# Self-attention with routed experts on one core: an earlier place for the expert tiles, weights asked for further ahead, and small moves between engines

## What was changed

ScalarE squares the keys into the products of distance 0, and VectorE multiplies distances 1 to 8 alone; the reduction waits for both. The mirroring of scores stands ahead of the row copy (`outputs`) on ScalarE. The counts `base` are written as integers, so that one conversion per chunk is left out. TensorE's `ranks` stands one place earlier. `START` goes from 4 to 2, `LEAD` from 3 to 11, and GpSimd waits for the landing of the tile two before instead of one before.

```diff
@@ -47,8 +47,8 @@
     OFFSET = E * (E - 1) // 2
     W = F + 2
     NX, NB, NY = 24, 7, 8
-    LEAD, AHEAD = 3, 67
-    PLACES, START = 8, 4
+    LEAD, AHEAD = 11, 67
+    PLACES, START = 8, 2
     P = 3
     FILL = 12
     DEMOD_EPS, LN_EPS = 1e-8, 1e-12
@@ -134,7 +134,7 @@
         at2, at3 = sb("at2", [128, J, E]), sb("at3", [128, TOP, J, E])
         row_x = sb("row_x", [128, C, TOP, J], i32)
         region = sb("region", [128, E])
-        base = sb("base", [128, C, E])
+        base = sb("base", [128, C, E], i32)
         ended = sb("ended", [128, E], i32)
         tiled = sb("tiled", [128, E], i32)
         full = sb("full", [128, LISTS + 1, E], i32)
@@ -205,7 +205,7 @@
 
         names = ["heads_in", "small_in", "norm_in", "b2_in", "b2_kept", "b2_placed", "w2_in", "filled", "fill_set", "one_set",
                  "const0", "const1", "squared", "b2_split", "style_ps", "style_ready", "dsum_ps", "std_ready",
-                 "demod_ready", "xT_ready", "kT_ps", "kT_ready", "k_ps", "kk_ready", "s_ready", "dup_ready", "sf_ready",
+                 "demod_ready", "xT_ready", "kT_ps", "kT_ready", "k_ps", "kk_ready", "own_ready", "s_ready", "dup_ready", "sf_ready",
                  "dif_ready", "prob_ready", "av_ready", "o_ps", "oT_ready", "z_ps", "zT_ready", "zt_ps", "z_ready",
                  "lg_ps", "gap_ready", "th_ready", "picked_ready", "rank_ps", "placed", "aimed", "weighed",
                  "slots_ready", "xg_ps", "xgT_ready", "h_ps", "h_ready", "y_ps", "y_ready",
@@ -368,8 +368,8 @@
                         for m in range(LATE - NY, LATE):
                             pool.wait_ge(y_out[m % NY], 16 * (m // NY + 1))
                         pool.sem_inc(s["y_landed"], LATE)
-                    elif n > LATE:
-                        confirm(n - 1)
+                    elif n > LATE + 1:
+                        confirm(n - 2)
 
                 def confirm(n):
 
@@ -394,6 +394,7 @@
                     for j in range(J):
                         scatter(C - 1, t, j)
                 places(C, 4, LAST + 1 - C * PLACES)
+                confirm(K - 2)
                 confirm(K - 1)
 
             @block.scalar
@@ -430,6 +431,8 @@
                         act.wait_ge(s["av_ready"], (c - 1) * J)
                     A.copy(kk[:, c % 2], tiles(pX).unsqueeze(2).broadcast_to([128, J, 2, F])
                            ).then_inc(s["kk_ready"], 1)
+                    act.wait_ge(s["kk_ready"], c + 1)
+                    A.activation(prod[:, :, 0], kk[:, c % 2, :, 0], ACT.Square).then_inc(s["own_ready"], 1)
 
                 def mirror(c):
                     act.wait_ge(s["s_ready"], c + 1)
@@ -516,10 +519,10 @@
                     if c + 3 < C:
                         load_tokens(c + 3)
                     places(c, 1, 2)
-                    if c:
-                        outputs(c - 1)
                     if c < C:
                         mirror(c)
+                    if c:
+                        outputs(c - 1)
                     places(c, 2, 3)
                     if c:
                         route(c - 1)
@@ -581,17 +584,18 @@
 
                 rsqrt(demod[:, :, :], dsum[:, :, :], dtmp[:, :, :], style2[:, :, :]).then_inc(s["demod_ready"], 1)
 
-                def window(half, j0, nj, dist):
+                def window(half, j0, nj, dist, r0=0):
 
                     whole = kk[:, :, :, :, :]
-                    return bass.AP(tensor=whole.tensor, offset=kk[:, half, j0].offset,
+                    return bass.AP(tensor=whole.tensor, offset=kk[:, half, j0].offset + r0 * D,
                                    ap=[list(whole.ap[0]), [2 * F, nj], [D, dist], [1, F]])
 
                 def scores(c):
 
                     dve.wait_ge(s["kk_ready"], c + 1)
-                    link(V.tensor_tensor(out=prod[:, :, :, :], in0=tiles(pX).unsqueeze(2).broadcast_to([128, J, R, F]),
-                                         in1=window(c % 2, 0, J, R), op=ALU.mult))
+                    link(V.tensor_tensor(out=prod[:, :, 1:R], in0=tiles(pX).unsqueeze(2).broadcast_to([128, J, R - 1, F]),
+                                         in1=window(c % 2, 0, J, R - 1, 1), op=ALU.mult))
+                    dve.wait_ge(s["own_ready"], c + 1)
                     V.tensor_reduce(out=SF[:, :, 0, :, 0:R].rearrange("p j h s -> p j s h"),
                                     in_=prod[:, :, :, :].rearrange("p j r (h d) -> p j r h d", d=D), axis=AX.X,
                                     op=ALU.add).then_inc(s["s_ready"], 1)
@@ -678,8 +682,7 @@
 
                 def complete(c):
 
-                    link(V.tensor_scalar(out=ended[:, :], in0=base[:, c], scalar1=0.0, scalar2=None, op0=ALU.add))
-                    link(V.tensor_scalar(out=full[:, c + 1], in0=ended[:, :], scalar1=7, scalar2=None,
+                    link(V.tensor_scalar(out=full[:, c + 1], in0=base[:, c], scalar1=7, scalar2=None,
                                          op0=ALU.logical_shift_right))
 
                 def complete_last():
@@ -955,10 +958,10 @@
                     places(c, 1, 2)
                     if c:
                         outputs(c - 1)
-                    places(c, 2, 4)
+                    places(c, 2, 3)
                     if c:
                         ranks(c - 1)
-                    places(c, 4, 5)
+                    places(c, 3, 5)
                     if c + 1 < C:
                         project(c + 1)
                     places(c, 5, 7)
```

More of the change, by code:

```diff
@@ L518, in _ @@
                     places(c, 1, 2)
+                    if c < C:
+                        mirror(c)
                     if c:
                         outputs(c - 1)
-                    if c < C:
-                        mirror(c)
                     places(c, 2, 3)
```

## The program it belongs to

```python
kx = modulated_linear(x, s, k_aff_w, k_aff_b, k_w, k_b).reshape(B, N, H, D)
scores = jnp.einsum('bnhd,bnjd->bnhj', kx, kx) / math.sqrt(D)
A = jax.nn.softmax(scores, axis=-1)
out = jnp.einsum('bnhj,bnjd->bnhd', A, kx).reshape(B, N, F)
z = modulated_linear(out, s, o_aff_w, o_aff_b, o_w, o_b).reshape(-1, F)
topk_vals, topk_idx = jax.lax.top_k(z @ Wr.T + br, 2)
topk_w = jax.nn.softmax(topk_vals, axis=-1)
out = 0
for e in range(8):
    cw = jnp.sum(topk_w * (topk_idx == e), axis=-1)
    out = out + cw[:, None] * (gelu(z @ W1[e].T + b1[e]) @ W2[e].T + b2[e])
return x + layernorm(out + z) * ln_w + ln_b
```

## The kernel as it stood

| | before |
|---|---|
| time, median of 3 runs | 357.35 us (355.82 to 358.47) |
| profiled execution: time / span | 356.81 us / 355.0 us |
| VectorE busy | 273.6 us (77%) |
| TensorE busy, matmuls | 262.4 us (74%) |
| ScalarE busy | 220.5 us (62%) |
| GpSimd busy | 166.2 us (47%) |
| DMA | 62.86 MB, mean 177 GB/s |
| chain that ended last, by engine | PE 39%, DVE 31%, ACT 11%, issue 8%, DMA 7%, SPq 2%, POOL 2% |

### Its profile

One profiled execution on the slowest core, in us unless ns is written; L12 is line 12 of the kernel. 1 busy time (PEld: TensorE's weight loads), 2 busy tenths in 40 slices (PEclk: granted clock), 3 DMA queues, 4 the chain that ended last, 5 costly groups with the idle time before them and its releaser, 6 DMA issues.

```text
span 355.0 us, 7151 instructions
## 1 busy us (share of the span) xinstructions
PE 262.4 (74%) x2028; PEld 236.1 (66%) x2028; DVE 273.6 (77%) x484; ACT 220.5 (62%) x649; POOL 166.2 (47%) x168
## 2 busy tenths in 40 slices
PE   3222932856775898899799889879999799959900
PEld 2002820944754798798699879769998799958600
DVE  2688999999999999999899899988169000039796
ACT  3433243055347859968986994994687377744791
POOL 6000005803821873784587378368657745423500
PEclk9999975695596999999999999999999899996975
DMA  6999998020147228416624731841684776895215
GB/s 222 402 422 416 414 417 371 30 70 15 37 112 204 73 79 228 127 39 155 183 70 120 192 92 48 215 127 51 166 209 152 199 198 171 206 343 203 65 59 177
DMA packets 35215, 62.86 MB, mean 177 GB/s; under 512 B 5389, under 2 KB 18911, under 8 KB 34923
## 3 DMA queue, kind: packets, MB, share of 16 engines
q1 hardware_dynamic: 29851, 52.11, 46.5%
q0 software_dynamic: 4320, 8.47, 6.8%
q10 hardware_dynamic: 1008, 1.84, 1.6%
HBM read 34.33 MB, written 28.52 MB: 177 GB/s over the span
## 4 chain that ended last, share of the span: by engine, by line
PE 39%; DVE 31%; ACT 11%; issue 8%; DMA 7%; SPq 2%; POOL 2%; ACTq 0%; POOLq 0%
PE pH L910 11%; PE pY L924 10%; DVE av L629 8%; DVE prod L593 6%; PE pO L855 5%; PE pZ L855 5%; DVE SF L595 4%; DMA yd<-fill,xg 3%; DMA xg<-xs 2%; ACT h L478 2%; PE pG L828 2%; DVE av L781 2%; ACT pair L445 1%; ACT L478 1%; ACT L445 1%
## 5 line engine op out<-in xcount | busy, mean ns | idle before, releaser
L359 POOL DMA_INDIRECT xs<-zrow,row_x x64 | 89.5, 1398 | 96.7 <-DVE zrow L660 78.1
L365 POOL DMA_INDIRECT yd<-fill,xg x71 | 71.0, 1000 | 73.6 <-ACT fill L486 34.1
L924 PE MATMUL pY<-w2T,h 128*128 x568 | 78.4, 283 | 8.4 <-ACT fill L486 5.5
L924 PEld LDWEIGHTS pY<-w2T,h 128*128 128x128 f32 x568 | 71.5, 198 | 11.1 <-issue 11.1
L478 ACT ACTIVATE h<-pH,w1b 128x128 f32<-128x128 f32 x224 | 64.5, 380 | 16.9 <-PE pH L910 16.9
L629 DVE TENSOR_TENSOR av<-pair 128x2048 f32<-128x2048 f32 x32 | 71.2, 2284 | 0.3
L910 PE MATMUL pH<-xgT,w1b 128*128 128x128 f32 x448 | 64.7, 291 | 1.9 <-issue 1.8
L910 PEld LDWEIGHTS pH<-xgT,w1b 128*128 128x128 f32 x448 | 58.2, 203 | 5.8 <-issue 5.4
L855 PE MATMUL pO<-ident,av 128*128 128x128 f32 x256 | 35.8, 301 | 8.4 <-DVE av L629 8.4
L593 DVE TENSOR_TENSOR prod<-pX,pair 128x4608 f32<-128x4608 f32 x8 | 39.6, 4948 | 2.8 <-ACT pair L431 2.8
L595 DVE TENSOR_REDUCE SF<-prod 128x576 f32<-128x4608 f32 x8 | 39.6, 4954 | 0.3
(11 more groups left out here) (154 smaller groups left out, 377.8 us busy)
## 6 DMA issues: line engine op xcount, KB each, us to landing
xs<-fill SPq DMA_DIRECT2D x21, 780.0 KB, 13.3
w1b<-in_w1s_dram SPq DMA_DIRECT2D x56, 258.0 KB, 2.9
xg<-xs SPq DMA_DIRECT2D x71, 65.0 KB, 2.4
av<-yd SPq DMA_DIRECT2D x8, 512.0 KB, 7.2
prod<-in_w1s_dram SPq DMA_DIRECT2D x8, 258.0 KB, 3.0
w2T<-in_w2t_dram SPq DMA_DIRECT2D x1, 2048.0 KB, 24.9
xall<-in_x_dram SPq DMA_DIRECT2D x1, 2048.0 KB, 28.8
out_dram<-av SPq DMA_DIRECT2D x8, 256.0 KB, 2.2
```

What stands on the lines that cost most here:

```text
L359: GP.indirect_dma_start(xs, index, zrow[:, c * J + j, t, :], None).then_inc(scattered[c], 16)
L365: GP.indirect_dma_start(yd, index, yb[:, n % NY, :], None, bounds_check=C * 128 * J * TOP - 1, oob_is_err=False).then_inc(y_out[n % NY], 16)
L924: PE.matmul(py, h[:, u, q], w[:, bass.ds(expert * (Q * F) + q * F, F)], start=q == 0, stop=False)
```

## On the chip

Slower: a run takes 1.4% more time than it did.

The kernel became slower: 361.77 us (median of 4 runs, 361.19 to 363.85) against 356.90 us of the kernel before in the same comparison, a ratio of 1.0144 with a 95% interval of 1.0087 to 1.0200. The profiled execution took 361.82 us, its span is 360.1 us (before: 356.81 and 355.0).

The account below looks back on a forecast made before the run. VectorE limits the first four chunks, VectorE and TensorE together the later ones, TensorE the tiles after the loop. 357.35 - 6 (loop) - 6.7 (stall, slow matmuls) + 0.5 (later count of landings) = 345 us, range 339 to 352.

Parts of the forecast that it names:

- START: After the loop: moves two tiles out of TensorE's wait for the last scatter, and so brings little itself.
- LEAD: Last tiles: eight more weights asked for ahead end TensorE's 4.74 us stall and about 2 us of slow matmuls, 6.7 us.
- the later confirmation of results: At the end: the later count of landings gives back perhaps 0.5 us.
- The way to the other side: Weight loads delay the first late tile, 8 us; ScalarE stalls, 0.5 us per full chunk; about 361 us; slower: chance 0.05.
- The gain in the loop: Loop over chunks: ends about 6 us earlier, 3 us from the first four chunks, perhaps 3 from the last four.

## Review

### Why the prediction was wrong

**The cause.** The forecast was 345 us; the time came out at 361.77 us against 356.90 us before, slower by 1.4%. The kernel is slower because of START: the changed kernel with START alone put back from 2 to 4 took 355.47 us, and the kernel before with START alone put from 4 to 2 took 364.37 us, 2.3% more. The rest of the change, the moves between engines (the square and the earlier mirroring on ScalarE, the integer counts, the earlier ranks, the later confirmation of results), is a gain. The times with these moves in place:

| | LEAD 3 | LEAD 11 |
|---|---|---|
| START 4 | 353.57 us | 355.47 us |
| START 2 | 361.52 us | 361.77 us |

**The steps that failed** are two terms of the sum: START, which was to bring little, and LEAD, which was to bring 6.7 us. START cost 6 to 8 us and LEAD brought nothing, at best; together they are most of the 17 us between forecast and result.

**START.** The prediction said "START moves two tiles out of the time in which TensorE waits for the last scatter, and so brings little itself". It looked only at the end of the program. There it was right: with START alone changed, nine tiles instead of eleven were left for that time, and TensorE waited 6.39 us instead of 2.38. But in the third and fourth chunk the earlier place puts a tile's work ahead of attention work in the fixed order of three engines. On ScalarE a gelu, two table loads of 1.28 us and a wait of 2.37 us for TensorE came ahead of the exponentials, for which VectorE, the limit of these chunks with 28.34 us of work in 29, then waited 3.02 and 1.94 us. On GpSimd the first tile's result came ahead of a scatter, which began at 87.26 us instead of 83.14 with START at 4. On TensorE the fourth chunk's first tile now waited 3.19 us for its rows. In the kernel before, START alone cost VectorE 2.48 and 2.52 us in the same chunks, in waits for the ranks from TensorE. When ScalarE's exponentials of these chunks were put ahead of the tile again, with START still at 2, VectorE's first wait went, but TensorE's wait for rows grew to 5.48 us and the kernel took 364.25 us: the costs are coupled, and mending ScalarE's order alone does not bring them back. How much each would cost without the others was not separated.

**LEAD.** The forecast counted on the end of a stall of 4.74 us on TensorE before one of the last tiles, and of the slow matmuls behind it, once eight more weight loads were asked for ahead. With LEAD alone put to 11 the stall did shrink, to 1.35 us, but that kernel took 359.23 us, 0.7% more. The eleven loads run while the last chunk's rows are scattered, whose landing then took 4.95 us instead of 2.35, and the first tile that needs these rows started after a gap of 4.99 us instead of 2.38. With START at 2 the two effects cancel: 361.52 us with LEAD at 3, 361.77 us with 11. Nor did SyncE stay ahead by eight loads: in the changed kernel it had asked for the rows of seven tiles in a row by 310.2 us, but the loads of results that come next wait for the count of landed ones and began at 316.94 us, and the rows of the tile that stalled were asked for behind them, at 319.27 us.

**The way to the other side.** The prediction did name eleven loads that hold back the rows of the first late tile (the first with rows of the last chunk) as its strongest rival, together with stalls of ScalarE of 0.5 us in each chunk, by the square and the mirroring that it took on, and gave 361 us for the two. The first half was found. The second was not: without the changes to START and LEAD the full chunks were shorter than before, 29.8 us instead of 30.3. START has no part in that rival, so that 361 us is close to the measured time by luck.

**The gain in the loop** was forecast at 6 us, half of it in the first four chunks, from less work on VectorE, and half in the last four. The first half was right: with START at 4 the fifth chunk's multiplication began at 124.32 us instead of 127.13, 2.8 us earlier. The second was too much: in the same run the loop ended 4.1 us earlier in all (243.32 instead of 247.37 us), which leaves 1.2 us for it. In these chunks VectorE spends its gain waiting 1.3 us in each for the exponentials from ScalarE. That TensorE and ScalarE set the length of these chunks is argued from such waits; no run took work off either of them. The moves between engines alone brought 1.1% (353.57 us with START and LEAD both as before).

**Not separated:** the later confirmation of results, priced at 0.5 us, and the earlier ranks; the 1.7 us more between the end of the loop and the first scatter of the last chunk; and 1.5 us in the seventh chunk of the changed kernel, where TensorE's granted clock had fallen to 0.54 from 180.9 to 184.4 us and the logits came 1.64 us late.

### What to carry to other kernels

Before moving a work item to an earlier place in a fixed program order, list on every engine what it now stands ahead of, and check at the first chunks, where the pipeline fills, that its inputs are there by then; an item whose inputs are late makes all that stands behind it late. Time saved on one of two nearly full engines is worth only what the other leaves free. Loads asked for further ahead can hold up whatever is in flight at that time, so look at what the critical path is moving just then.

### What the runs showed of the hardware that was not expected

A scatter by GpSimd of one block of 128 rows took about 0.96 us at some times and 1.90 us while VectorE did the weighted sum. In the changed kernel with START put back to 4 the scatters from 90.77 to 95.18 us lasted 1.89 to 1.90 us, with the weighted sum running from 87.34 to 96.2. During the multiplication of keys they took 0.96 us (the changed kernel with the exponentials put ahead, 98.56 us). The weighted sum reads two operands from SBUF, the multiplication one from SBUF and one from PSUM; that this is what makes the difference is not shown, as no run isolates what the two engines share.

After an idle time of 9.06 us TensorE's group of eight matmuls took 2.04 us instead of 1.06, and the next tile's first group still 1.72 us; the granted clock was 0.50 of full speed from 284.71 to 290.2 us, the lower of its two levels (1.2 instead of 2.4 GHz), and 0.97 from there to 294 us. These two tiles took 3.87 and 2.62 us instead of about 2.0, so the wait for rows cost another 2.4 us behind it. In the kernel before a gap of 2.38 us had made the first tile 3.55 us long, at a granted clock of 0.54 from 277.01 to 280 us.
